# A graph network's last stage on one core: who adds, who takes low parts, and how the output is grouped

### What is the reference?

```python
def _L1_gnn_ref(x, edge_index, W1, b1, W2, b2, gamma, beta):
    src, dst = (edge_index[0], edge_index[1])
    agg = jax.ops.segment_sum(x[src], dst, num_segments=N)
    h = agg + x
    h = jax.nn.relu(h @ W1 + b1) @ W2 + b2
    mean = jnp.mean(h, axis=0)
    var = jnp.var(h, axis=0)
    h = (h - mean) * jax.lax.rsqrt(var + BN_EPS) * gamma + beta
    return h + x

x = _layernorm(x + _L0_gnn_ref(x, ...), axis=-1)
x = _layernorm(x + _L1_gnn_ref(x, edge_index, ...), axis=-1)     # the output
```

### What was edited?

The low parts of the hidden layer are taken by VectorE. The batch statistics have three groups (tiles 0 and 1, tile 2, tile 3) with other orders of the scaling on both engines. Of the ten output tiles, 1, 3, 5 and 7 are turned and added as before; for 0, 2, 4, 6, 8 and 9 TensorE multiplies the two parts of x by twice the identity into PSUM and adds the turned zt as a true product on top, and the statistics and the final scaling read PSUM. The banks of PSUM are dealt out anew, and the output groups are 3, 4, 2 and 1 tiles.

```diff
         ident = keep("ident", [128, 128], F32)
         ones = keep("ones", [128, 128], F32)
         ones_r = keep("ones_r", [128, 128], R32)
+        twice_r = keep("twice_r", [128, 128], R32)
         ec = keep("ec", [P, 2, KC], F32)
         nil = keep("nil", [P, 128], F16)
         ident_h = keep("ident_h", [P, 128], F16)
...
         H_BANKS = (4, 5, 6, 7)
         X1_GROUPS = ((0, HALF), (5, 7), (7, J))
         X1_LOW_DVE, X1_LOW_POOL = (0, 1, 2, 3, 4, 7, 9), (5, 6, 8)
-        BN_GROUPS = ((0, FT - 1), (FT - 1, FT))
+        BN_GROUPS = ((0, 2), (2, 3), (3, FT))
+        FIRST_COLUMNS = 2 * P
         M_BANKS = (0, 1, 2, 3)
         SPLIT_AT = STEPS + KEPT
-        OUT_GROUPS = ((0, 3), (3, 6), (6, 8), (8, J))
+        OUT_GROUPS = ((0, 3), (3, 7), (7, J - 1), (J - 1, J))
+        OUT_BANKS = (4, 5, 6, 7, 0, 1, 2, 3, 5, 7)
+        ADDED_BY_DVE = (1, 3, 5, 7)
+        STATS_ORDER = (0, 2, 1, 4, 3, 6, 5, 8, 7, 9)
         def widths(c):
             return min(W, N - c * W)
 
...
             pool.wait_ge(wa_ready, 2 * FT)
             pool.memset(crc[:, :, N:], 0).then_inc(padded, 1)
 
-            def hidden_low(c, t):
-                pool.wait_ge(a1_hi, c * FT + t + 1)
-                at_least(pool, m2_sum, c)
-                pool.tensor_tensor(a1l[:, t, :], a1[:, t, :], a1h[:, t, :].bitcast(F32),
-                                   ALU.subtract).then_inc(a1_lo, 1)
-
             for j in X1_LOW_POOL:
                 split_x1(pool, j, x1_lo)
-            for c in range(CH):
-                for t in range(FT):
-                    hidden_low(c, t)
 
         @block.scalar
         def _(act):
 
             act.wait_ge(consts, 3)
             act.activation(ones_r[:, :], ones[:, :], ACT.Copy).then_inc(consts_v, 1)
+            act.activation(twice_r[:, :], ident[:, :], ACT.Copy, scale=2.0).then_inc(consts_v, 1)
 
             def take_weights(i):
 
...
                 if t:
                     hidden_high(CH - 1, t - 1)
             hidden_high(CH - 1, FT - 1)
-            for t in range(FT - 1):
-                take_z_tile(CH - 1, t)
-
 
             def batch_std(g):
                 lo, hi = BN_GROUPS[g]
...
 
             def norm_z(t, h):
                 half = slice(h * HW, (h + 1) * HW)
+                act.wait_ge(bn_ready, 1 + (t >= 2) + (t >= 3))
                 act.activation(zt[:, t, half], zt[:, t, half], ACT.Identity, bias=bsc[:, t, 1:2],
                                scale=bsc[:, t, 0:1]).then_inc(z_normed_act, 1)
 
+            take_z_tile(CH - 1, 0)
+            take_z_tile(CH - 1, 1)
             batch_std(0)
-            take_z_tile(CH - 1, FT - 1)
-            act.wait_ge(bn_ready, 1)
-            norm_z(0, 0)
+            take_z_tile(CH - 1, 2)
+            norm_z(1, 0)
             batch_std(1)
-            norm_z(1, 0)
-            norm_z(0, 1)
             norm_z(1, 1)
+            take_z_tile(CH - 1, 3)
+            norm_z(2, 0)
+            batch_std(2)
+            norm_z(2, 1)
+            norm_z(3, 1)
+
+            def final_tile(j):
+
+                source = x_f[:, j, :] if j in ADDED_BY_DVE else ps[0:P, OUT_BANKS[j], :]
+                act.activation(x_f[:, j, :], source, ACT.Identity, bias=mv[:, j, 0:1],
+                               scale=rstd[:, j:j + 1]).then_inc(out_ready, 1)
+
             for g, (lo, hi) in enumerate(OUT_GROUPS):
                 act.wait_ge(out_var, hi)
                 act.activation(rstd[:, lo:hi], mv[:, lo:hi, 1], ACT.Sqrt, bias=eps[0:P, :]).then_inc(out_std, 1)
-                act.wait_ge(out_rstd, g + 1)
+                if hi < J:
+                    act.wait_ge(out_rstd, g + 1)
                 for j in range(lo, min(hi, J - 1)):
-                    act.activation(x_f[:, j, :], x_f[:, j, :], ACT.Identity, bias=mv[:, j, 0:1],
-                                   scale=rstd[:, j:j + 1]).then_inc(out_ready, 1)
+                    final_tile(j)
 
         @block.vector
         def _(dve):
...
 
             mlp_low(0)
 
+            def hidden_low(c, t):
+                dve.wait_ge(a1_hi, c * FT + t + 1)
+                at_least(dve, m2_sum, c * FT)
+                dve.tensor_tensor(a1l[:, t, :], a1[:, t, :], a1h[:, t, :].bitcast(F32),
+                                  ALU.subtract).then_inc(a1_lo, 1)
+
             def batch_stats(c, tiles):
                 for t in tiles:
                     dve.wait_ge(z_ready, c * FT + t + 1)
                     dve.bn_stats(bstats[:, t, c, :], zt[:, t, c * W:c * W + widths(c)]).then_inc(bn_stat, 1)
             for c in range(CH):
+                if c:
+                    for t in range(FT):
+                        hidden_low(c - 1, t)
                 with dve.If(general != 0):
                     for j in range(J):
                         dve.wait_ge(wide_hi, c * J + j + 1)
...
                     mlp_low(1)
                 else:
                     batch_stats(c - 1, range(FT))
-
-            def norm_z(t, h):
-                half = slice(h * HW, (h + 1) * HW)
-                dve.tensor_scalar(zt[:, t, half], zt[:, t, half], bsc[:, t, 0:1], bsc[:, t, 1:2],
+            for t in range(FT):
+                hidden_low(CH - 1, t)
+
+            def norm_z(t, lo, hi):
+                dve.tensor_scalar(zt[:, t, lo:hi], zt[:, t, lo:hi], bsc[:, t, 0:1], bsc[:, t, 1:2],
                                   ALU.mult, ALU.add).then_inc(z_normed, 1)
 
-            for g, (lo, hi) in enumerate(BN_GROUPS):
-                batch_stats(CH - 1, range(lo, hi))
+            def batch_moments(g):
+                lo, hi = BN_GROUPS[g]
                 dve.wait_ge(bn_stat, (CH - 1) * FT + hi)
                 for t in range(lo, hi):
                     dve.bn_aggr(bmv[:, t, :], bstats[:, t, :, :]).then_inc(bn_var, 1)
+
+            def batch_scale(g):
+                lo, hi = BN_GROUPS[g]
                 dve.wait_ge(bn_std, g + 1)
                 dve.reciprocal(bsc[:, lo:hi, 0], bsc[:, lo:hi, 0]).then_inc(bn_step, 1)
                 dve.wait_ge(bn_step, 3 * g + 1)
...
                 dve.wait_ge(bn_step, 3 * g + 3)
                 dve.tensor_tensor(bsc[:, lo:hi, 1], cols[:, 3, lo:hi], bmv[:, lo:hi, 0], ALU.subtract)\
                    .then_inc(bn_ready, 1)
-                dve.wait_ge(bn_ready, g + 1)
-                norm_z(hi - 1, 0)
-            norm_z(FT - 2, 1)
-            norm_z(FT - 1, 1)
+
+            batch_stats(CH - 1, (0, 1))
+            batch_moments(0)
+            batch_scale(0)
+            dve.wait_ge(bn_ready, 1)
+            norm_z(0, 0, HW)
+            batch_stats(CH - 1, (2,))
+            batch_moments(1)
+            norm_z(0, HW, N)
+            batch_scale(1)
+            batch_stats(CH - 1, (3,))
+            batch_moments(2)
+            batch_scale(2)
+            dve.wait_ge(bn_ready, 3)
+            norm_z(3, 0, FIRST_COLUMNS)
+            norm_z(3, FIRST_COLUMNS, HW)
 
             def finish_scale(g):
 
...
                 dve.scalar_tensor_tensor(mv[:, lo:hi, 0], mv[:, lo:hi, 0], -1.0, rstd[:, lo:hi],
                                          ALU.mult, ALU.mult).then_inc(out_rstd, 1)
 
-            for g, (lo, hi) in enumerate(OUT_GROUPS):
+            def add_twice(j):
+
+                dve.wait_ge(z_turned, j + 1)
+                dve.scalar_tensor_tensor(x_f[:, j, :], x_f[:, j, :], 2.0, ps[0:P, OUT_BANKS[j], :], ALU.mult,
+                                         ALU.add).then_inc(out_added, 1)
+
+            def out_stats(j):
+
+                if j in ADDED_BY_DVE:
+                    dve.wait_ge(out_added, ADDED_BY_DVE.index(j) + 1)
+                    source = x_f[:, j, :]
+                else:
+                    dve.wait_ge(z_turned, j + 1)
+                    source = ps[0:P, OUT_BANKS[j], :]
+                dve.bn_stats(stats[:, j, :], source).then_inc(out_stat, 1)
+
+            def out_moments(g):
+                lo, hi = OUT_GROUPS[g]
+                dve.wait_ge(out_stat, 1 + max(STATS_ORDER.index(j) for j in range(lo, hi)))
                 for j in range(lo, hi):
-                    dve.wait_ge(z_turned, j + 1)
-
-                    dve.scalar_tensor_tensor(x_f[:, j, :], x_f[:, j, :], 2.0, ps[0:P, j % 8, :], ALU.mult,
-                                             ALU.add).then_inc(out_added, 1)
-                if g:
-                    finish_scale(g - 1)
-                for j in range(lo, hi):
-                    dve.wait_ge(out_added, j + 1)
-                    dve.bn_stats(stats[:, j, :], x_f[:, j, :]).then_inc(out_stat, 1)
-                for j in range(lo, hi):
-                    dve.wait_ge(out_stat, j + 1)
                     dve.bn_aggr(mv[:, j, :], stats[:, j, :]).then_inc(out_var, 1)
-            finish_scale(len(OUT_GROUPS) - 1)
+
+            out_stats(0)
+            add_twice(1)
+            out_stats(2)
+            out_stats(1)
+            out_moments(0)
+            add_twice(3)
+            out_stats(4)
+            finish_scale(0)
+            out_stats(3)
+            add_twice(5)
```

(68 more changed lines are left out.)

### What did one profiled run look like?

The page is one execution under the profiler, slowest core; times in us unless marked ns, Lnnn a source line. Parts: engine busy times, 40 slices in busy tenths (PEclk is TensorE's granted clock), DMA queues, the critical chain, the costliest instruction groups (busy, mean ns, idle before and its releaser), DMA issues.

```text
span 622.9 us, 7890 instructions
## 1 busy us (share of the span) xinstructions
PE 548.1 (88%) x2783; PEld 459.1 (74%) x2783; DVE 462.6 (74%) x985; ACT 424.4 (68%) x652; POOL 20.1 (3%) x39
## 2 busy tenths in 40 slices
PE   5678676699999499999999999999999989999970
PEld 2436443589999378888778867777788889999870
DVE  6999988787876478989999799999788470202066
ACT  2498998577576978688776879997973374333334
POOL 1000000000000000000000000000000022011200
PEclk9988878699999879999999999999999999999977
DMA  8200000700000800000000310000001200000005
GB/s 223 21 2 1 2 0 2 284 21 2 1 0 1 303 2 0 1 1 0 1 1 2 132 37 1 1 1 1 2 0 68 67 1 1 2 2 1 0 1 164
DMA packets 12372, 21.04 MB, mean 34 GB/s; under 512 B 2492, under 2 KB 5734, under 8 KB 12331
## 3 DMA queue, kind: packets, MB, share of 16 engines
q1 hardware_dynamic: 12331, 20.51, 10.4%
HBM read 17.95 MB, written 2.56 MB: 33 GB/s over the span
## 4 chain that ended last, share of the span: by engine, by line
PE 60%; DVE 18%; issue 10%; ACT 9%; POOL 1%; DMA 1%; POOLq 0%; SPq 0%; ACTq 0%; DVEq 0%
PE ps L1631 11%; PE ps L1633 11%; PE ps L1632 11%; PE ps L1591 3%; PE ps L1593 3%; PE ps L1592 3%; PE ps L1606 3%; PE ps L1666 2%; PE ps L1667 2%; DVE oh_key L1067 2%; DVE weighed L1055 2%; DVE duo L1241 1%; DVE bl L1275 1%; ACT pen L426 1%; DVE oh_src L1060 1%
## 5 line engine op out<-in xcount | busy, mean ns | idle before, releaser
L1631 PE MATMUL ps<-wh,bh 128*125 128x512 f32 x360 | 148.0, 411 | 10.1 <-DVE wl L1265 6.3
L1633 PE MATMUL ps<-wh,bl 128*125 128x512 f32 x360 | 143.3, 398 | 0.0
L1632 PE MATMUL ps<-wl,bh 128*125 128x512 f32 x360 | 143.2, 398 | 0.0
L1631 PEld LDWEIGHTS ps<-wh,bh 128*125 128x125 f32 x360 | 67.7, 188 | 27.1 <-DVE wl L1265 8.3
L1633 PEld LDWEIGHTS ps<-wh,bl 128*125 128x125 f32 x360 | 67.7, 188 | 17.2
L1632 PEld LDWEIGHTS ps<-wl,bh 128*125 128x125 f32 x360 | 67.7, 188 | 14.6
L1481 PE MATMUL ps<-oh_key,oh_src 125*128 125x230 f16 (+24 forms) x315 | 56.2, 296 | 21.2 <-ACT oh_src L696 13.4
L841 ACT ACTIVATE wh<-ps 128x512 fp32r<-128x512 f32 x46 | 27.5, 598 | 51.0 <-PE ps L1633 49.7
L1481 PEld LDWEIGHTS ps<-oh_key,oh_src 125*128 125x128 f16 x315 | 27.5, 110 | 41.3 <-DVE oh_key L1067 33.3
L1275 DVE TENSOR_TENSOR bl<-duo,bh 128x1250 fp32r<-128x1250 f32 x36 | 52.4, 1454 | 0.9 <-ACT bh L849 0.9
L1265 DVE TENSOR_TENSOR wl<-ps,wh 128x512 fp32r<-128x512 f32 x46 | 31.6, 686 | 26.2 <-ACT wh L841 26.0
(11 more groups left out here) (178 smaller groups left out, 1138.5 us busy)
## 6 DMA issues: line engine op xcount, KB each, us to landing
raw<-in_L_gnn_spline_w SPq DMA_DIRECT2D x5, 2048.0 KB, 7.9
x_f<-in_x SPq DMA_DIRECT2D x1, 2240.0 KB
base<-in_L_gnn_base_w SPq DMA_DIRECT2D x6, 256.0 KB, 8.8
out<-x_f SPq DMA_DIRECT2D x2, 672.0 KB
w_st<-in_L_gnn_W SPq DMA_DIRECT2D x1, 1024.0 KB, 8.9
w1f<-in_L_gnn_W SPq DMA_DIRECT2D x1, 1024.0 KB, 5.2
w2f<-in_L_gnn_W SPq DMA_DIRECT2D x1, 1024.0 KB, 5.2
out<-x_f SPq DMA_DIRECT2D x2, 448.0 KB
```

Source lines behind the costliest of these rows:

```text
L1631: pe.matmul(o, high, wh[q % 2][:, :], start=start, stop=False)
L1632: pe.matmul(o, high, wl[q % 2][:, :], start=False, stop=False)
L1633: last = pe.matmul(o, low, wh[q % 2][:, :], start=False, stop=stop)
```

### How long did it take before?

| | |
|---|---|
| median of 3 runs | 624.67 us |
| profiled execution | 624.65 us, span 622.9 us |
| TensorE matmul busy | 548.1 us (88%) |
| VectorE busy | 462.6 us (74%) |
| ScalarE busy | 424.4 us (68%) |
| GpSimd busy | 20.1 us (3%) |

### What did the forecast say?

The end was set in turn by the last output layer, a chain of short VectorE steps and the stores; the second release moving from 614.7 to 611.8 us moves the end about 2.9 us, to 621.7 us (620.7 to 623.3).

### Faster or slower?

The kernel needs nearly the same time, 0.25% less.

The changed kernel took 623.82 us (median of 20 runs, 621.82 to 626.52), the kernel before 625.12 us (median of 20, 624.05 to 626.85). The ratio is 0.9975 with a 95% interval of 0.9966 to 0.9985: 1.6 us less, by the interval 0.9 to 2.1 us (the two medians are 1.3 us apart). The forecast was 621.7 us, with a range of 620.7 to 623.3: the direction was right and the gain about half of the forecast, so that the time lies above the range.

The account below looks back on a forecast made before the run.

Parts of the forecast that it names:

- The stores' drain: End of the kernel: stores run without a gap at about 290 GB/s, seven tiles behind the second release, as before.
- the second release: End of ScalarE's last scaling in the second output group: forecast at 611.8 us, before 614.7 us.
- The last output layer ends 1.1 us earlier: Output layer: TensorE waits for two low parts, GpSimd's 2.10 us; VectorE takes 0.5 us each, about 1.1 us gained.
- The third group of batch statistics gives 0.9 us more: Before the first turned tile: one part missing at the last scale, about 0.9 us; VectorE's first output operation at 600.5 us.
- The second output group is released 2.9 us earlier: Output stage: six VectorE additions go; scale for tiles 3 to 6 at 609.0, ScalarE ready at 611.8 instead of 614.7.
- Seven tiles remain behind the second release in both orders: Final stores: the same seven tiles drain after the second release, so the end moves with it, about 2.9 us.
- The true f32 products cost what transposes cost: TensorE in the output stage: 0.22 us each at half clock, as transposes; last tile turned by 609.3 us, ahead of VectorE.
- twice a transpose: Milder case of the slower rival: f32 products into PSUM at this price give 624.2 us; chance of slower overall 0.04.
- half clock: TensorE's turning stage: the last tile is turned by 609.3 us even at this clock, ahead of VectorE.
- The smaller last store is hidden: End of the kernel: the smaller last store disappears in the drain of seven tiles behind the second release.

### Why was the prediction too hopeful?

The forecast was 2.9 us less, and 1.6 us were measured. The main cause is that the new output groups gave back a good part of what the rest won: the end stage became shorter by 2.07 us only. Counted from the last relu to the end of the span it took 34.34 us where it took 36.41. With the old groups of 3, 3, 2 and 2 tiles put back and all else left changed it took 33.01 us, and the kernel's time was 622.51 us: the ratio to before is 0.9958 (0.9943 to 0.9972), against 0.9975 (0.9966 to 0.9985) with groups of 3, 4, 2 and 1.

Between the forecast of 621.7 us and the measured 623.82 lie four terms. The stores' drain grew by 0.47 us where the forecast had it unchanged; the second release came 0.36 us less early than forecast; the forecast started from a single execution of 624.65 us, and the median of 20 is 625.12, 0.47 us more; and 0.8 us lie between the 2.07 us of the two traces and the 1.3 us between the two medians, which the scatter of the runs can hold. The first two lie in the prediction's account of the end stage, the last two do not.

Point by point, as the prediction put it:

- *The last output layer ends 1.1 us earlier, since VectorE makes the low parts faster than GpSimd.* Right, a little less: two low parts took 1.10 us instead of 2.10, and with this alone the end came 0.96 us earlier behind the last relu. The forecast had 0.5 us each and they took 0.55.
- *The third group of batch statistics gives 0.9 us more.* Right: VectorE's first output operation came 14.22 us behind the relu, against 15.05 with the low parts changed alone, so 0.83 us. The forecast put it at 14.0. TensorE's adding has no part in it: with all ten tiles added by VectorE the figure was 14.14.
- *The second output group is released 2.9 us earlier.* Mis-sized: 2.54 us. The stage started 0.2 us later than forecast, and the scale of the four tiles was ready 0.1 us later on top of that (22.81 us behind the last relu, where the forecast had 22.5); the four scalings took 2.84 us, as forecast. Reading x from PSUM helped ScalarE by little: 0.67 us for such a tile against 0.71 by the starts of neighbouring operations.
- *Seven tiles remain behind the second release in both orders, so the end moves with it.* This is the step that failed. From the second release to the end the kernel took 8.69 us after and 8.22 before, 0.47 us more, and 8.70 again in a second program with the same groups. The bytes are the same, but they took longer: the rate fell to 196 GB/s at 619.6 us where it had held 246 to 346 before. A slow slice alone is not the measure: with the old groups and all ten tiles added by VectorE it fell to 224 in one and the drain took 8.08 us. With the old groups back and nothing else put back the drain took 8.07 us, with the last two groups merged to one of three tiles 8.41 us.

  So the grouping makes the difference. The last release is not the reason: it came 3.52 us behind the second with groups 3, 4, 2 and 1 and 3.52 us with groups 3, 3, 2 and 2, and 2.12 us with the last two merged, where the drain was still 0.34 us longer than with the old groups. One thing goes with the store of four tiles: SyncE's second issue of the next group took 1.65, 1.69 and 1.61 us in the three programs with such a store, and 0.44 to 0.46 us in the five with the old groups. In the changed kernel the last tile's store was issued 0.72 us behind its release for it. Whether this is what lengthens the drain stays open: with the last two groups merged the last issue ended 4.10 us behind the second release, earlier than the 4.61 us with the old groups put back, and the drain was longer all the same.

  The Trainium skill ("DMA: Bandwidth & Descriptors", "Anatomy of one DMA — SWDGE (gpsimd) path") gives a transfer issued by GpSimd a fixed cost besides its bytes. Whether the like of it acts in these stores, which SyncE issues, no run here shows: groups 3, 3, 2, 2 and 3, 4, 2, 1 have the same number of stores and 0.62 us between them.
- *The true f32 products cost what transposes cost.* Wrong. The forecast took eight instructions of a broadcast stretch for eight products; each product is two instructions. In the changed kernel eight such instructions, four products, start 0.88 us ahead of what follows (603.40 to 604.28 us), 0.22 us a product, and four transposes 0.43 us, 0.11 each. By the prediction's own reckoning twice a transpose would have left a gain of only half a us. It did no harm, because a second assumption erred the other way, which is luck and not foresight: the forecast reckoned with half clock, and TensorE kept full clock. That is not owed to the products with x: with all ten tiles added by VectorE, and no such product, TensorE idled 1.85 us ahead of its first turns and kept full clock as well. With VectorE's low parts alone, where the old order left 3.79 us idle as before, its clock read 0.55 in the same stretch. It is the earlier first turns that go with the full clock. The last tile was turned at 609.34 us and VectorE never waited for one after the first.
- *The smaller last store is hidden.* Not shown: merged with the group before it the drain was 0.28 us shorter. Cutting it small did not release it earlier either (3.52 us behind the second release in both groupings).

The rows after that show the prices of products and transposes (timeline of TensorE; L1794 are products, L1792 transposes):

```profile
602.97 0.60 PE L1792 MATMUL ps<-ident,zt 128*125 128x128 f32 x4
603.40 1.04 PE L1794 MATMUL ps<-ident,zt 128*125 128x128 f32 x8
604.28 0.60 PE L1792 MATMUL ps<-ident,zt 128*125 128x128 f32 x4
...
608.30 1.04 PE L1794 MATMUL ps<-ident,zt 128*125 128x128 f32 x8
```

What TensorE's adding is worth was also less than one would read from the operation count. Six additions of 0.59 us are gone from VectorE. But ahead of the scale that lets the second group go, VectorE has four additions and eight statistics now, where the old order had eight additions and six statistics, so only two operations are saved there. With the old groups in both, and all ten tiles added by VectorE in the old order, the second release came 1.12 us later (26.06 against 24.94 us behind the relu), and the kernel took 623.98 us against 622.51.

That leaves the last 0.5 us, between the 2.07 us of the traces and the 1.6 us of the times. The interval of the times reaches 2.1 us, so there need be no cause. A candidate was the extra ScalarE operation at the start. Added alone to the kernel before it gave a ratio of 1.0006 (0.9993 to 1.0020). The last relu started at 586.49, 587.95 and 588.44 us in the three profiled programs without the early operation, and at 585.86, 586.99, 587.18, 587.82 and 588.56 us in the five with it. That is a scatter of 2.7 us with no order in it, and the profile after happened to be the latest of all. A cost of up to some tenths of a us at the start is neither shown nor excluded, and nor is one from VectorE's low parts ahead of the last relu.

### What carries over to other kernels?

Where the stores drain without a gap behind a release, as here behind the second, count the groups by when that store can start and how long ScalarE's chain to it is: the second group made one tile larger delayed its release by 0.71 us here. Cutting the last store to one tile bought nothing, since its root and inverse came behind ScalarE's other scalings and it was released no earlier. Look also at how long the queue's own issues take: the same number of bytes in stores of other sizes took 8.07 to 8.70 us to drain. Lay two traces on each other at the last event that the change leaves alone; here equal spans of 622.9 us hid an end stage 2.07 us shorter. And a bundle of changes can be timed as a whole and still hold a part that costs: undoing the groups alone brought the gain from 1.6 us (0.9 to 2.1) to 2.6 us (1.7 to 3.6).

### What did the runs show of the hardware?

- An f32 product of 128 columns was two instructions and took 0.22 us at full clock, a transpose of the same size one instruction and 0.11 us. In a summed row the count of instructions is not the count of products.
- TensorE's clock read 1.00 in the kernel after from 597.0 to 608.7 us, through nearly all turns, and 0.50 from 601.2 to 605.0 us before, behind 3.79 us of idle time. In the kernel with all ten tiles added by VectorE it idled 1.85 us ahead of its first turns and its clock stayed at 1.00. With VectorE's low parts alone it idled 3.79 us and did nothing but turns from then on: the clock read 0.55 from 601.2 to 605.0 us and 1.00 from 605.0 to 608.7 us, so it rose again during transposes:

```profile
601.20:605.00 3.80, 3.25 (x15) 3.25 (x16) 3.19 (x6) 1.47 (x2) 0.00 (x0) 0.55 0.02 4
605.00:608.70 3.70, 2.94 (x27) 2.75 (x26) 3.70 (x10) 0.30 (x1) 0.00 (x0) 1.00 0.00 0
```

- SyncE's issue of a transfer of two or three tiles on 13 partitions took 0.44 to 0.46 us where the store of the group before had three tiles (five programs), and 1.61 to 1.69 us where it had four (three programs). Why was not tried.
- Statistics read from PSUM cost VectorE the same as from SBUF: 0.69 us against 0.68 us for 125x512. The single scaling of the last tile did not: 0.81 us from PSUM, 0.55 us from SBUF, with the same operation and shape.
